# The product delta*u of a selective scan moved from VectorE to GpSimd and ScalarE, with a new order of calls

### Which function is being tuned?

```python
x_conv = silu(conv(x_ssm))                    # u, 256 channels
dt_low, B, C = split(x_conv @ W_x)            # 64, 16 and 16 columns
delta = softplus(dt_low @ W_dt + b_dt)
# for every step t, channel d and state n (16 states)
h = exp(delta[t] * A) * h + delta[t] * B[t] * u[t]
y[t] = sum_n h * C[t]                         # then + u*D, and * silu(z)
```

### What does the change do?

`delta*u` is computed by GpSimd into a new SBUF tile `du`, right after the sum that completes `delta`, and a ScalarE copy brings it to the PSUM bank that the inputs read. ScalarE's waits before it overwrites `x_conv` and `delta` go by GpSimd's product now. The decay ring has 7 pairs in place of 8, which makes room for `du`. The order of calls changes on all queues; on VectorE `delta_u` is gone, the gating of the first block stands behind the statistics of a later batch, and the first batch's statistics and normalization come ahead of the constants. The copies that split the feed-forward weights, and what depends on them, come later. Thirty small matmuls on zeros are put ahead of TensorE's first wait.

```diff
-A_SLOTS, H_SLOTS = 8, 4
+A_SLOTS, H_SLOTS = 7, 4
...
+        du = sb("du", [P, SEQ])
...
         @block.scalar
...
+            def copy_du(s, ahead, c):
...
+                act.wait_ge(du_made, b * DC + c + 1)
+                wait(act, input_ready, unit_of(b, c * PAIRS) * PAIR)
+                nc.scalar.activation(du_ps[:, :], du[:, :], ACT.Copy).then_inc(du_ready, 1)
...
             def step(s):
+                exp_table()
+                softplus_logs(s, 0, 1)
+                decays(s, 0, [3])
+                gated_rows(s, -1, 1)
                 normed_rows(s, 1)
-                softplus_logs(s, 0, 1)
-                gated_rows(s, -1, 1)
-                decays(s, 0, range(3, 7))
+                decays(s, 0, range(4, 11))
                 finish(s, -2)
...
+                exp_table()
+                decays(s, 0, [11])
                 copy_x_dbl(s, 1)
+                decays(s, 0, [12])
+                softplus_parts(s, 1, 0)
+                copy_du(s, 0, 1)
                 upper_rows(s, -1)
...
+                second_gelus(s, -1, [0])
                 gated_rows(s, 0, 0)
...
+                copy_du(s, 1, 0)
+                second_gelus(s, -1, range(1, 3))
                 softplus_parts(s, 1, 1)
...
+                second_gelus(s, -1, [3])
...
         @block.gpsimd
...
+            def delta_u(s, ahead, c):
...
+                pool.wait_ge(delta_ready, q + 1)
+                pool.wait_ge(xconv_ready, (b + 1) * DC)
+                wait(pool, du_ready, q)
+                nc.gpsimd.tensor_tensor(du[:, :], delta[:, c, :], x_conv[:, conv_slot(s, ahead, c), :], ALU.mult).then_inc(du_made, 1)
...
                 products(s, 0, [8])
+                add_logs(s, 1, 0)
+                delta_u(s, 1, 0)
                 pre_root(s, 2)
...
         @block.vector
...
-                nc.vector.tensor_tensor(du_ps[:, :], delta[:, c, :], x_conv[:, conv_slot(s, ahead, c), :], ALU.mult).then_inc(du_ready, 1)
...
             def step(s):
-                units(s, 0, [1])
-                gate(s, -1, 1)
                 units(s, 0, [2])
                 result_stats(s, -2)
                 deltas(s, 0, 1)
                 add_residual(s, -1)
+                units(s, 0, [3])
                 o1_stats(s, -1)
-                units(s, 0, range(3, 5))
+                units(s, 0, range(4, 6))
                 x2_stats(s, -1)
-                units(s, 0, range(5, 7))
+                units(s, 0, range(6, 8))
                 lower_rows(s, -1)
-                units(s, 0, [7])
-                delta_u(s, 0, 1)
-                gated_products(s, -1, [0])
                 units(s, 0, [8])
-                gated_products(s, -1, [1])
+                gated_products(s, -1, range(0, 2))
+                pre_stats(s, 2)
                 gate(s, 0, 0)
-                pre_stats(s, 2)
                 gated_products(s, -1, [2])
                 deltas(s, 1, 0)
                 gated_products(s, -1, [3])
                 units(s, 0, range(9, 16))
-                delta_u(s, 1, 0)
-                units(s, 1, [0])
+                units(s, 1, range(0, 2))
+                gate(s, 0, 1)
...
+            dve.wait_ge(x_loaded, 16)
+            stats("pre", 0, xh)
             dve.wait_ge(early_loaded, EARLY)
...
         @block.tensor
...
+            for _ in range(30):
+                nc.tensor.matmul(work[0][:, 0:P], whole[:, 0, 0:P], whole[:, 0, 0:P], start=True, stop=True)
             pe.wait_ge(early_loaded, EARLY)
```

More of the change, by code:

```diff
@@ L281, in head @@
                 store_rows(s, 0)
-                load_wide(s, 0, range(0, 3))
-                weights_row(s, 0)
+                load_wide(s, 0, [1])
+                load_wide(s, 0, [0])
+                load_wide(s, 0, [2])
+                load_wide(s, 0, [5])
                 load_wide(s, 0, [4])
                 load_wide(s, 0, [3])
+                load_wide(s, 0, [7])
                 load_wide(s, 0, [6])
-                load_wide(s, 0, [5])
-                load_wide(s, 0, [7])
                 load_x(s, 2)
@@ L291, in head @@
                 store_rows(s, 1)
-                load_wide(s, 1, range(0, 3))
+                load_wide(s, 1, [1])
+                load_wide(s, 1, [0])
+                load_wide(s, 1, [2])
+                load_wide(s, 1, [5])
                 load_wide(s, 1, [4])
                 load_wide(s, 1, [3])
+                load_wide(s, 1, [7])
                 load_wide(s, 1, [6])
-                load_wide(s, 1, [5])
-                load_wide(s, 1, [7])
+                weights_row(s, 0)
                 load_x(s, 3)
@@ L300, in head @@
                 store_rows(s, 2)
-                load_wide(s, 2, range(0, 3))
+                load_wide(s, 2, [1])
+                load_wide(s, 2, [0])
+                load_wide(s, 2, [2])
+                load_wide(s, 2, [5])
                 load_wide(s, 2, [4])
                 load_wide(s, 2, [3])
+                load_wide(s, 2, [7])
                 load_wide(s, 2, [6])
-                load_wide(s, 2, [5])
-                load_wide(s, 2, [7])
                 load_x(s, 4)
@@ L309, in head @@
                 store_rows(s, 3)
-                load_wide(s, 3, range(0, 3))
+                load_wide(s, 3, [1])
+                load_wide(s, 3, [0])
+                load_wide(s, 3, [2])
+                load_wide(s, 3, [5])
                 load_wide(s, 3, [4])
+                load_wide(s, 3, [3])
                 store_out(s, 0)
-                load_wide(s, 3, [3])
+                load_wide(s, 3, [7])
                 load_wide(s, 3, [6])
-                load_wide(s, 3, [5])
-                load_wide(s, 3, [7])
                 load_x(s, 5)
@@ L319, in head @@
                 store_rows(s, 4)
-                load_wide(s, 4, range(0, 3))
+                load_wide(s, 4, [1])
+                load_wide(s, 4, [0])
+                load_wide(s, 4, [2])
+                load_wide(s, 4, [5])
                 load_wide(s, 4, [4])
-                store_out(s, 1)
+                load_wide(s, 4, [3])
             def step(s):
-                load_wide(s, 0, [3])
+                store_out(s, -3)
+                load_wide(s, 0, [7])
                 load_wide(s, 0, [6])
-                load_wide(s, 0, [5])
-                load_wide(s, 0, [7])
                 load_x(s, 2)
@@ L331, in step @@
                 store_rows(s, 1)
-                load_wide(s, 1, range(0, 3))
+                load_wide(s, 1, [1])
+                load_wide(s, 1, [0])
+                load_wide(s, 1, [2])
+                load_wide(s, 1, [5])
                 load_wide(s, 1, [4])
-                store_out(s, -2)
+                load_wide(s, 1, [3])
             def tail(s):
-                load_wide(s, -2, [3])
+                store_out(s, -5)
+                load_wide(s, -2, [7])
                 load_wide(s, -2, [6])
-                load_wide(s, -2, [5])
-                load_wide(s, -2, [7])
                 load_residual(s, -2)
                 store_rows(s, -1)
-                load_wide(s, -1, range(0, 3))
+                load_wide(s, -1, [1])
+                load_wide(s, -1, [0])
+                load_wide(s, -1, [2])
+                load_wide(s, -1, [5])
                 load_wide(s, -1, [4])
+                load_wide(s, -1, [3])
                 store_out(s, -4)
-                load_wide(s, -1, [3])
+                load_wide(s, -1, [7])
                 load_wide(s, -1, [6])
-                load_wide(s, -1, [5])
-                load_wide(s, -1, [7])
                 load_residual(s, -1)
@@ L413, in x_conv_silu @@
                 wait(act, skip_added, (b - back) * DC + c + 1)
-                wait(act, du_ready, (b - back) * DC + c + 1)
+                wait(act, du_made, (b - back) * DC + c + 1)
                 nc.scalar.activation(x_conv[:, conv_slot(s, ahead, c), :], work[(3, 2)[c]][:, :], ACT.Silu,
@@ L448, in softplus_parts @@
                 wait(act, decay_ready, unit_of(b - 1, (c + 1) * PAIRS) * PAIR)
-                wait(act, du_ready, q - DC + 1)
+                wait(act, du_made, q - DC + 1)
                 nc.scalar.activation(delta[:, c, :], work[2 + c][:, :], ACT.Relu, bias=bdt[:, c:c + 1]).then_inc(relu_ready, 1)
+            def copy_du(s, ahead, c):
+                if not s.has(ahead):
+                    return
+                b = s.i + ahead
+                act.wait_ge(du_made, b * DC + c + 1)
+                wait(act, input_ready, unit_of(b, c * PAIRS) * PAIR)
+                nc.scalar.activation(du_ps[:, :], du[:, :], ACT.Copy).then_inc(du_ready, 1)
             def softplus_logs(s, ahead, c):
@@ L587, in head @@
                 z_silus(s, 2, range(0, 2))
+                exp_table()
+                decays(s, 1, [11])
                 copy_x_dbl(s, 2)
+                decays(s, 1, [12])
+                softplus_parts(s, 2, 0)
+                copy_du(s, 1, 1)
                 upper_rows(s, 0)
-                softplus_parts(s, 2, 0)
-                gates(s, 0, [0])
```

(215 more changed lines are left out.)

371 lines of the change are left out of this document (185 added, 186 removed).

### Where does the old version spend its time?

How to read it: one execution, slowest core, us unless ns; L and a number is a source line. 1 busy time by engine, 2 the same in 40 slices (tenths; PEclk the granted TensorE clock), 3 DMA queues, 4 the chain that set the end, 5 groups by cost and what they waited for, 6 DMA issues and landing times. The chain is left out here.

```text
span 1310.3 us, 17821 instructions
## 1 busy us (share of the span) xinstructions
PE 1079.6 (82%) x5120; PEld 746.4 (57%) x5120; DVE 1158.7 (88%) x1803; ACT 913.7 (70%) x1358; POOL 1005.1 (77%) x888
## 2 busy tenths in 40 slices
PE   4557897989989797988889797998979798867755
PEld 2345665656657565665656565665656566555533
DVE  1799998999999999999999999999999999998510
ACT  2745776887878686787868688777868778774332
POOL 3586978888787888888788888878888887676622
PEclk9766998999989898998989899998989999887969
DMA  5724160614335160623516161432517052250000
GB/s 190 275 92 175 52 224 27 223 44 147 135 99 178 43 242 10 198 86 110 172 50 226 42 212 41 139 143 86 190 43 241 11 186 90 100 181 2 1 8 10
DMA packets 64516, 154.73 MB, mean 118 GB/s; under 512 B 4912, under 2 KB 30320, under 8 KB 64112
## 3 DMA queue, kind: packets, MB, share of 16 engines
q1 hardware_dynamic: 64416, 153.56, 34.9%
HBM read 148.30 MB, written 6.82 MB: 118 GB/s over the span
## 5 line engine op out<-in xcount | busy, mean ns | idle before, releaser
L791 POOL TENSOR_TENSOR state<-state,bc_wide 128x1024 f32<-128x1024 f32 x256 | 610.1, 2396 | 110.5 <-DVE state L1117 110.5
L1117 DVE TENSOR_TENSOR_SCAN state<-decay,b_in 128x512 f32<-128x512 f32 x512 | 594.4, 1203 | 0.0
L1425 PE MATMUL y<-ident,state 128*128 128x128 f32 x2048 | 292.9, 298 | 59.5 <-POOL state L791 59.3
L382 ACT ACTIVATE decay<-delta,a_neg 128x512 f32<-128x512 f32 x512 | 325.5, 712 | 14.8 <-POOL delta L801 14.1
L1112 DVE TENSOR_TENSOR b_in<-du,bc_wide 128x512 f32<-128x512 f32 x512 | 327.8, 686 | 0.6
L1425 PEld LDWEIGHTS y<-ident,state 128*128 128x128 f32 x2048 | 264.9, 155 | 108.2 <-POOL state L791 75.9
L1443 PE MATMUL work<-hid_a,h 128*128 128x512 f32 x512 | 228.4, 600 | 8.7 <-DVE hid_a L1200 8.7
L1443 PEld LDWEIGHTS work<-hid_a,h 128*128 128x128 f32 x512 | 95.4, 191 | 122.0 <-issue 108.6
L485 ACT ACTIVATE whole<-work,s 128x512 f32<-128x512 f32 x64 | 44.1, 689 | 133.6 <-PE work L1459 133.6
L1459 PE MATMUL work<-xf_hi,w_r 128*128 128x512 f32 x128 | 68.7, 537 | 71.4 <-DVE hid_a L1200 49.3
L1513 PE MATMUL work<-xn_t,w_conv 128*128 128x512 f32 x256 | 116.2, 607 | 1.8 <-DMA s<-in_s 1.8
(11 more groups left out here) (101 smaller groups left out, 1491.7 us busy)
## 6 DMA issues: line engine op xcount, KB each, us to landing
bc_wide<-bc_rows SPq DMA_DIRECT2D x128, 1024.0 KB, 6.8
xh<-in_x SPq DMA_DIRECT2D x16, 256.0 KB, 9.4
x_res<-in_x SPq DMA_DIRECT2D x16, 256.0 KB, 2.8
out<-out_t SPq DMA_DIRECT2D x16, 256.0 KB, 6.6
h<-in_h SPq DMA_DIRECT2D x1, 1024.0 KB, 7.6
h_r<-h_raw SPq DMA_DIRECT2D x1, 1024.0 KB, 7.0
bc_rows<-dbl SPq DMA_DIRECT2D x16, 64.0 KB, 1.6
decay<-in_conv_w SPq DMA_DIRECT2D x1, 512.0 KB, 3.4
```

Source lines behind the costliest of these rows:

```text
L382: nc.scalar.activation(decay[:, unit_of(b, u) % A_SLOTS, k, :], delta[:, c, :], ACT.Exp, scale=a_neg[:, c, n:n + 1]).then_inc(decay_ready, 1)
L791: nc.gpsimd.tensor_tensor(state[:, slot, :, :], state[:, slot, :, :], bc_wide[:, g, 1, :, :], ALU.mult).then_inc(prod_ready, 1)
L1117: nc.vector.tensor_tensor_scan(state[:, slot, k, :], decay[:, whole_unit % A_SLOTS, k, :], b_ps[:, k, :], 0.0, ALU.mult, ALU.add).then_inc ...
L1425: done = mm(y_ps[:, t, :], state[:, u % H_SLOTS, k, t * P:(t + 1) * P], ident[:, :], is_transpose=True, start=False, stop=u % PAIRS == PAI ...
```

### What were the times without the change?

| | before |
|---|---|
| median of 3 runs | 1304.93 us (1296.53 to 1309.36) |
| profiled execution | 1312.1 us, span 1310.3 us |
| busy VectorE (DVE) | 1158.7 us, 88% of the span |
| busy TensorE (PE) | 1079.6 us, 82% |
| busy GpSimd (POOL) | 1005.1 us, 77% |
| busy ScalarE (ACT) | 913.7 us, 70% |
| mean granted TensorE clock | 0.92 |

### What did the forecast say?

VectorE was taken to set the pace (582.82 of 605 us busy); 4.1 us net over 16 batches, 66 us, plus about 8 us at the start gave 1304.9 - 74 = 1231 us; predicted 1233 us, range 1212 to 1262.

### Faster or slower?

Change in run time: -3.8%.

The changed kernel takes 1254.17 us (median of 4 runs, 1252.12 to 1255.62), the kernel before 1303.72 us in the same comparison: a ratio of 0.962, 95% interval 0.957 to 0.967, so 49.6 us less. The runs of the kernel before spread over 12.8 us (1296.53 to 1309.36), those of the changed one over 3.5 us. The traced execution of before and two of the four runs with the product put back on VectorE (1347.53 and 1356.12 us) count as slow, over 1.5% above the fastest run of their kernel, and no verdict needs them.

What follows compares the result with a forecast made beforehand.

Steps and rivals of the forecast that it cites:

- The main cause: VectorE's second delta*u product takes 3.58 us against 0.69, the excess read as waiting for GpSimd; both leave, 3.9 us a batch.
- VectorE's freed time: The change takes delta*u off VectorE: 32 instructions, 62.6 us, 1957 ns each.
- GpSimd and ScalarE did have room: GpSimd gains two passes of 1.28 us, about 65 us a batch; ScalarE's two copies fit its idle 18 us a batch.
- The copies: Each ScalarE copy of delta*u can run behind the scans of the pair before, 2.3 us.
- The gating's wait: VectorE's first gating waited 25.8 us for TensorE; next statistics put ahead of it count for 0.6 us a batch.
- new handshakes: Handshakes between VectorE, ScalarE and GpSimd, together with the shorter ring, cost 0.4 us a batch.
- The net 4.1 us a batch: Gain per batch after the handshakes and shorter ring, taken over 16 batches: 66 us.
- The start: Splitting copies, which waited 4.69 us for weights, and the constants leave the first batch's path: about 8 us.
- The base: The kernel before was taken at 1304.9 us, and the summed gain of 74 us subtracted from it.
- The strongest way to the other side: ScalarE reaches each copy late, VectorE stalls 2.5 us at both channel blocks, 80 us in all: about 1311 us.

### Why was the prediction right in direction and too large?

The prediction was 1233 us, in a range of 1212 to 1262 us; it measured 1254.17 us, 49.6 us less than before where some 72 were forecast. (Its own sum gave 1231 us; no term stands for the other 2.)

**The main cause was named rightly.** Of the 32 products delta*u on VectorE, which read two SBUF tensors, 14 took about 3.6 us and the others about 0.7; the difference was a wait for GpSimd's products. With the product left on VectorE in the old order and only one operand read from PSUM (and u left out of the product), every product took at most 0.70 us and the kernel 1252.58 us, 51 us less. Taking those stalls away is the main cause: by itself it is worth as much as the whole change (1254.17 us), which takes them away by moving the product. The Trainium skill, "SBUF — State Buffer", section "Who interferes with whom", says that a VectorE instruction with two SBUF inputs contends with a GpSimd instruction that reads SBUF, as an exclusive lock. This case agrees (3.58 us beside GpSimd's products, 0.68 us with a PSUM operand), and it shows that the wait can be longer than one instruction of the other engine: 6.72 us, past three boundaries between GpSimd's instructions, with the product back on VectorE in the new order.

**VectorE's freed time was sized rightly.** Forecast were 62.6 us; its busy time fell by 63.1 us in the two traces.

**GpSimd and ScalarE did have room.** GpSimd was forecast at 65 us a batch and measured 63.1. The copies were hidden behind the scans: one wait of 5.7 us in the whole run.

**The gating's wait was undervalued, and for the wrong reason.** 0.6 us a batch was credited to the new order; 20.1 us over the run went, 1.6 us in a steady batch. It needed no new order: it was the tail of the stall. TensorE stood idle for 3.47 us behind the late gated product, its granted clock was then 0.50 for 5.4 us, and the sums for the gating came late. With the products unstalled in the old order that wait fell from 25.8 to 7.3 us.

**The step that failed: all of VectorE's freed time was taken off the batch, with 0.4 us against it for new handshakes.** The handshakes themselves cost about that: VectorE's waits ahead of its inputs grew from 0.6 to 6.0 us over the run, 0.3 us a batch. But the sum had no term for the results of other engines that VectorE, with time freed, comes to sooner. In the two traces the waits ahead of the feed-forward's gated products grew from 12.5 to 38.0 us and those ahead of the lower parts of its input from 8.9 to 18.0 us: 34.6 us, 2.2 us a batch. That is more than the 22 us of bare products that left VectorE (32 of 0.69 us), and these were not collected. With the stalls gone and the products still on VectorE in the old order, a steady batch took 70.7 us; the change gives 71.0 us. The wait can't simply be filled either: one pair of scans with its inputs, moved into it, made the kernel 33 us slower.

**The net 4.1 us a batch held in the steady stretch, by luck.** A steady batch went from 75.1 to 71.0 us. The unpriced waits, 2.6 us there, were made up by the gating's wait (1.0 us more than credited), by a wait of the statistics that went too (0.4 us), and by VectorE's busy time, which fell from 72.4 to 67.8 us where 3.9 were counted: every steady batch had a long product.

**But it was counted 16 times.** From the first input to the last scan the 16 batches became 52.0 us shorter in the two traces, not 66. Most of the difference is in the first five batches, 9.2 us where 20.5 were counted. Only 3 of their 10 products were long, and 3.6 us of work on the weights was put off into them.

**The start was worth less than 8 us.** The first input came at 37.95 us in place of 45.47, 7.5 us earlier, but of these 3.6 us are the maxima over the weights' lower parts on VectorE, which used to run ahead of it and now run between the units. The parts of the start (the constants, the splitting copies, the matmuls on zeros) were not tried one by one.

**The base.** The durations came from an execution of 1312.1 us and were taken off a median of 1304.9 us. Most of the 10.7 us between the traces' difference (60.3) and the medians' (49.6) is this. That faster executions have fewer long products, and so less to lose, is argued: the kernel before has one trace, with 14 long products.

**The strongest way to the other side** (ScalarE late at every copy) did not happen in the change, but did in the move alone in the old order: 32.7 us of waits for the copy, 1321.09 us; with the copy one activation earlier 1289.51 us. The order did not earn the gain, but it kept the move from losing it.

### What carries over to other kernels?

When one instruction of a group takes five times as long as its twin, look at what GpSimd does in that time and at how many of its operands lie in SBUF, before counting on its busy time; moving it, or putting one operand in PSUM, can then give back more than the excess of its own record: with an operand in PSUM and u left out the trace was 59.6 us shorter for 40.5 us less busy time, as the gating behind it had waited too. A move to another engine needs an order of its own: the same move gave 1321, 1290 or 1254 us (the last with an earlier start as well). Time freed on a busy engine counts only up to the next chain through the other engines, here the rounds of the feed-forward's first layer.

### What did the runs show of the hardware that was not expected?

- VectorE's product that meets GpSimd's can wait for more than the instruction under way. In the kernel before, the product from 663.26 us came while GpSimd's third product of four ran, let the fourth go first, and ended at 666.84 us, 0.6 us behind it. Near a boundary the outcome differs from meeting to meeting: with the product back on VectorE in the new order, one that started 0.19 us ahead of GpSimd's next product took 6.72 us, and one that started 0.17 us ahead took 0.75 us. The kernel before, with such meetings, spread over 12.8 us in four runs, the changed one over 3.5 us; that the meetings make the spread is not shown.
- It seems to work both ways. GpSimd's small power of a variance (`rstd_pre`) took 1383 ns in the mean before, where VectorE's softplus corrections ran beside it, and 1018 ns after, where it stands behind them; GpSimd's whole gain of work, 40.9 us of products, raised its busy time by only 15.2 us. That GpSimd waited there for VectorE's operands in SBUF was not tried by itself.
- An idle stretch of 3.47 us on TensorE was followed by 5.4 us at a granted clock of 0.50, and 16 transposes there took 3.62 us in place of 1.91. Over eight steady batches the mean granted clock was 0.95 before; with the products unstalled in the old order it was 0.99.
